# Packing the last 65 keys, turning expert weights by DMA, and reordering the start of the state-space stage in a perceiver block

### What is the reference?

```python
# x: (32, 64, 256)   ctx: (32, 1601, 192)
x = x + cross_attention(layernorm(x), ctx, Wq, Wkv, Wproj, bproj)   # 16 heads of 64, 1601 keys
x = x + state_space(layernorm(x), ...)                              # inner width 512, state 16
x = x + expert_mix(layernorm(x), ...)                               # 8 experts, hidden 1024

# state space, per batch element
x_proj, z = split(x @ W_in.T)
x_conv = silu(conv_b + sum(xp[:, k:k+l] * conv_w[:, k] for k in range(4)))
x_dbl  = x_conv @ W_xproj.T                    # B (16), C (16) and one number for the step size
dt     = clip(softplus(x_dbl[..., -1]), 0.001, 0.1)
h      = clip(exp(clip(dt*A, -20, 0)) * h + clip(dt*B, -10, 10) * x_t, -100, 100)   # 64 steps, h0 = 0
y      = (sum_s h*C) * silu(z) + x_conv * D;   out = y @ W_out.T

# experts: a gate g of shape (batch, 8), here over the 64 positions, mixes the weights
W1 = einsum('be,eoi->boi', g, eW1);  W2 = einsum('be,eoi->boi', g, eW2)
y  = relu(x @ W1.T + g @ eb1) @ W2.T + g @ eb2
```

### What does the change do?

There are three parts.

**Attention.** The last block of keys is packed. The 63 free rows of `lT`'s last block get the high halves of the first 63 rest keys, and the same rows of `yN` hold those keys again; so `lT` against the high half (192 columns, 128 rows) covers low x high of 65 keys and high x high of 63. The high x high product of the remaining two keys and high x low of all 65 go into one product of 192 columns and 67 rows (JX = 67). In place of a product of 384 and one of 192 columns there are two of 192. For this DVE makes two small casts beside the large one, POOL one more cast per batch element, and SP loads the rest keys in four transfers instead of one.

**State space.** The small projection comes ahead of the four quarters of turning, all low halves are POOL's, the spreading is split by what it spreads, the step sizes are worked out in one pass over all four groups straight from PSUM, and the first step of the scan multiplies the input alone, since the state is zero.

**Experts.** The weights are cut into halves by POOL as they lie (`cut`), and turned by two DMA transposes a stage (`turn`, 128x1024 16-bit numbers each); PE, ACT and the column tiles drop out of it.

```diff
+    def cut(self, pool, wnat, st):
+        nat = wnat.rearrange("p e (w h a) -> p h w e a", h=2, a=4)
+        hi, lo = (v.rearrange("p (h w e a) -> p h w e a", h=2, e=E, a=4) for v in self.nat16[st % 2])
+        for h in range(2):
+            pool.tensor_copy(hi[:, h], nat[:, h]).then_inc(self.nat_hi, 1)
+        for h in range(2):
+            pool.wait_ge(self.nat_hi, 2 * st + h + 1)
+            pool.tensor_tensor(lo[:, h], nat[:, h], hi[:, h], ALU.subtract).then_inc(self.nat_lo, 1)
+    def turn(self, sp, st):
+        sp.wait_ge(self.nat_lo, 2 * st + 2)
+        for to, cut in zip(self.W16[st % 2], self.nat16[st % 2]):
+            sp.dma_start_transpose(to, cut).then_inc(self.w_turned[st % 2], 16)
...
-                    sp.dma_start(s[0:JR, 0:CTX], a["ctxR"][be]).then_inc(done, 16)
+                    rest = a["ctxR"][be]
+                    sp.dma_start(s[0:JR, 0:CTX], rest).then_inc(done, 16)
+                    sp.dma_start(s[JR:P, 0:CTX], rest[0:P - JR, :]).then_inc(done, 16)
+                    sp.dma_start(s[0:JR, CTX:2 * CTX], rest).then_inc(done, 16)
+                    sp.dma_start(s[JR:JX, CTX:2 * CTX], rest[P - JR:, :]).then_inc(done, 16)
...
+                    pool.tensor_copy(tail_hi[0:JR, :], s[0:JR, CTX:2 * CTX]).then_inc(hi_cut, 1)
+                    pool.tensor_copy(N_[:, JT, 0:CTX], s[:, 0:CTX]).then_inc(hi_cut, 1)
+                    pool.wait_ge(hi_cut, hi_cuts(K))
+                    pool.tensor_tensor(N_[0:JX, JT, CTX:], s[0:JX, CTX:2 * CTX], tail_hi[0:JX, :], ALU.subtract).then_inc(piece_cut, 1)
...
-                for n in range(JN):
-                    k = P if n < JT else JR
-                    pe.matmul(psO[:, 0:2 * CTX], hT[G % 2][0:k, n, :], yN[b][0:k, n, :], start=(n == 0), stop=False)
-                    ins = pe.matmul(psO[:, 0:CTX], lT[G % 2][0:k, n, :], yN[b][0:k, n, 0:CTX], start=False, stop=(n == JN - 1))
-                ins.then_inc(summed, 1)
+                for n in range(JT):
+                    pe.matmul(psO[:, 0:2 * CTX], hT[G % 2][:, n, :], yN[b][:, n, :], start=(n == 0), stop=False)
+                    pe.matmul(psO[:, 0:CTX], lT[G % 2][:, n, :], yN[b][:, n, 0:CTX], start=False, stop=False)
+                pe.matmul(psO[:, 0:CTX], lT[G % 2][:, JT, :], yN[b][:, JT, 0:CTX], start=False, stop=False)
+                pe.matmul(psO[:, CTX:2 * CTX], hT[G % 2][0:JX, JT, :], yN[b][0:JX, JT, CTX:], start=False,
+                          stop=True).then_inc(summed, 1)
...
+                dve.tensor_copy(ph[G % 2][:, J:J + JX - JR], prob[G % 2][:, J - JX + JR:J])
                 dve.tensor_copy(ph[G % 2][:, 0:J], prob[G % 2]).then_inc(hi_kept, 1)
+                if G >= 2:
+                    dve.wait_ge(lo_turned[G % 2], 16 * (G // 2))
+                dve.tensor_copy(pl[G % 2][:, J:], prob[G % 2][:, JT * P:JT * P + P - JR]).then_inc(tail_kept, 1)
...
                     if g:
                         pe.wait_ge(x_copied, g + 1)
-                        for q in range(3):
-                            turn(g - 1, q)
                         dbl(g - 1)
-                        turn(g - 1, 3)
+                        turns(g - 1)
...
+                spread_dbl(0, 2)
+                dbl(NG - 1)
+                spread_dbl(0, 0)
                 pe.wait_ge(xd_kept, NG)
+                spread_dbl(1, 2)
+                spread_dbl(1, 0)
+                turns(NG - 1)
+                for part in range(2):
+                    spread_dbl(part, 1)
...
                 for g in range(NG):
-                    low(pool, g, (0, 1))
+                    pool.wait_ge(x_hi, g + 1)
+                    for k in range(KD):
+                        ins = pool.tensor_tensor(x16[:, k, :, 1, :], ...)
...
-                low(dve, NG - 1, (2, 3))
-                step_sizes(0, NG - 1)
-                step_sizes(1)
+                small_low(NG - 1)
+                step_sizes()
...
+            for g in range(NG):
+                dve.wait_ge(u_done, g + 1)
+                dve.tensor_scalar(h2[g][:, :], psU[g], Bb[:, g, 0:1], None, ALU.mult).then_inc(h2_done, 1)
             own_c(0)
             own_c(1)
-            for t in range(T):
+            for t in range(1, T):
...
-            for g in range(NG):
-                pool.memset(hs[g][1][:, :], 0.0).then_inc(clipped, 1)
...
+            load_natural(sp, 2)
+            for st in range(1, NST):
+                if st >= 2:
+                    for m in mixed:
+                        sp.wait_ge(m, 4 * (st - 1))
+                room.turn(sp, st)
+                if st + 2 < NST:
+                    load_natural(sp, st + 2)
...
-                        if v % 2 == 0 and st + 1 < NST:
-                            turn_weights(pe, st + 1, v // 2)
...
-                        if v % 2 == 0 and st + 1 < NST:
-                            keep_rows(act, st + 1, v // 2)
```

More of the change, by code:

```diff
@@ L371, in transfers, with hi_cuts @@
         def transfers(part):
-            return 2 if part in (2, 3) else 1
+            return {2: 2, 3: 2, 7: 4}.get(part, 1)
+        def hi_cuts(K):
+            return K + 1 + (K + 1) // PIECES
         def loaded_by(K):
@@ L1157, in _, with turns @@
+                def turns(g):
+                    for q in range(4):
+                        turn(g, q)
                 pe.wait_ge(ss_in, 128)
                 project(0, 0)
-                for g in range(NG + 1):
-                    if g < NG:
-                        project(g, 1)
-                    else:
-                        pe.wait_ge(xd_kept, NG - 1)
-                        pe.wait_ge(zs_done, NG)
-                        pe.wait_ge(spread_set, 1)
-                        spread_dbl(0)
+                for g in range(NG):
+                    project(g, 1)
@@ new lines, in keep_turned, with scale_x @@
+                def keep_turned(g):
+                    for q in range(4):
+                        act.wait_ge(x_turned, 4 * g + q + 1)
+                        act.activation(Xtm[:, g * TB + 2 * q:g * TB + 2 * q + 2, :].rearrange("p a c -> p (a c)"),
+                                       bank(psum, 1 + q % 3).bitcast(F16), ACT.Copy).then_inc(xtm_kept, 1)
+                def scale_x(g):
+                    for k in range(KD):
+                        act.activation(xD[:, k, g * GT:(g + 1) * GT], xs[g % 2][:, k, :], ACT.Copy, scale=Dp[:, k:k + 1])
@@ new lines, in _ @@
+                for g in range(NG):
+                    act.wait_ge(in_done, 2 * g + 2)
+                    act.activation(zs[:, :, g * GT:(g + 1) * GT], psum[:, 2048:].rearrange("p (k n) -> p k n", k=KD),
+                                   ACT.Sigmoid).then_inc(z_sig, 1)
+                    if g:
+                        keep_small(g - 1)
+                        keep_turned(g - 1)
+                    act.wait_ge(taps, 16 * g + 16)
+                    if g >= 2:
+                        act.wait_ge(xd_done, g - 1)
+                        act.wait_ge(x_lo, g - 1)
+                    act.activation(xs[g % 2][:, :, :], xc[:, :, :], ACT.Sigmoid).then_inc(x_sig, 1)
@@ L1272, in small_low, with step_sizes @@
                     dve.tensor_tensor(lo, psum[0:XR, 0:GT].rearrange("p (t b) -> p b t", b=GB), hi, ALU.subtract).then_inc(xd_kept, 1)
[L1274 to L1279 removed]
+                def step_sizes():
+                    spread_out = [bank(psum, 4 + q, NG * T) for q in range(3)]
+                    v = w
+                    dve.wait_ge(abc_done[2], 2)
+                    step(dve.tensor_scalar(v[0], spread_out[2], 0.0, None, ALU.min))
+                    dve.wait_ge(dt_exp, 1)
                     step(dve.tensor_scalar(v[2], v[1], 2.0, None, ALU.add))
@@ L1400, in _ @@
             sp.wait_ge(gate_in, 16 * 7)
+            sp.wait_ge(ln.turned, 6)
+            room.turn(sp, 0)
         @block.vector
         def _(dve):
-            dve.wait_ge(m8_in, 16)
-            dve.wait_ge(cleared, 2)
             def own_c(f):
@@ L1756, in _ @@
                 ins.then_inc(g_mm, 1)
-                turn_weights(pe, 0, 1)
-            @block.scalar
-            def _(act):
-                for j in range(2):
-                    keep_rows(act, 0, j)
         h_done = sem("h_done")
@@ L1804, in _ @@
         def _(pool):
-            make_columns(pool, 1)
-            for st in range(NST):
-                for j in range(2 if st else 0):
-                    cut(pool, st, j)
-                if st + 2 < NST:
-                    make_columns(pool, st + 2)
+            for st in range(1, NST):
+                pool.wait_ge(wnat_in[st % 2], 16 * ((st + 1) // 2))
+                if st >= 2:
+                    pool.wait_ge(w_turned[st % 2], 32 * (st // 2))
+                room.cut(pool, wnat[st % 2][:, :, :], st)
         @block.tensor
@@ L1815, in mix @@
                 n = 4 * st + v
-                pe.wait_ge(lo_cut, 2 * st + v // 2 + 1)
-                steps = [(h, w, g) for h in range(2) for w, g in ((whi, 0), (whi, 1), (wlo, 0))]
```

(2 more changed lines are left out.)

241 lines of the change are left out of this document (84 added, 157 removed).

### Where does the old version spend its time?

One profiled execution on the slowest core, in us unless ns is written; L12 is line 12 of the kernel. 1 busy time (PEld: TensorE's weight loads), 2 busy tenths in 40 slices (PEclk: granted clock), 3 DMA queues, 4 the chain that ended last, 5 costly groups with the idle time before them and its releaser, 6 DMA issues. The chain is left out here.

```text
span 2587.9 us, 59578 instructions
## 1 busy us (share of the span) xinstructions
PE 2456.0 (95%) x23988; PEld 1539.3 (59%) x23988; DVE 1751.5 (68%) x3205; ACT 1203.0 (46%) x2045; POOL 1794.1 (69%) x1483
## 2 busy tenths in 40 slices
PE   5999999999999999999999999999987789899998
PEld 3666666666666666666666666666643222466665
DVE  5666666666666666666666666666648799766665
ACT  3344343333434434443433343343336798556665
POOL 4777777777777787877777777777611599565553
PEclk8999999999999999999999999999999899999999
DMA  7889989989899998989999998989950000021221
GB/s 202 175 181 186 185 184 173 196 171 185 183 182 186 182 183 177 191 171 190 179 189 179 185 184 174 191 175 190 187 125 1 21 1 1 17 76 52 60 60 44
DMA packets 1061507, 373.42 MB, mean 144 GB/s; under 512 B 983824, under 2 KB 1031568, under 8 KB 1061104
## 3 DMA queue, kind: packets, MB, share of 16 engines
q1 hardware_dynamic: 1061232, 369.61, 71.0%
HBM read 122.02 MB, written 4.19 MB: 49 GB/s over the span
## 5 line engine op out<-in xcount | busy, mean ns | idle before, releaser
L570 PE MATMUL psum<-yN,hT 128*128 128x384 f16 (+1 forms) x3328 | 839.2, 327 | 10.6 <-DMA lT<-xT 6.8
L571 PE MATMUL psum<-yN,lT 128*128 128x192 f16 (+1 forms) x3328 | 816.4, 246 | 0.0
L553 PE MATMUL psum<-yT,Q 128*128 128x512 f16 (+2 forms) x4096 | 744.7, 334 | 0.0
L553 PEld LDWEIGHTS psum<-yT,Q 128*128 128x128 f16 x4096 | 377.3, 97 | 374.3 <-issue 87.6
L509 POOL TENSOR_TENSOR pl<-prob,ph 128x1601 f16<-128x1601 f32 x128 | 414.2, 3236 | 223.5 <-DVE ph L855 220.1
L846 DVE TENSOR_REDUCE mx<-psum 128x1 f32<-128x801 f32 (+1 forms) x512 | 500.3, 987 | 88.1 <-PE psum L553 82.3
L509 POOL TENSOR_TENSOR xT<-xT 128x1601 f16<-128x1601 f32 x128 | 413.3, 3229 | 175.6 <-DVE xT L855 129.3
L570 PEld LDWEIGHTS psum<-yN,hT 128*128 128x128 f16 (+1 forms) x3328 | 325.9, 98 | 219.8 <-issue 14.1
L730 ACT ACTIVATE xT<-psum,nb 128x1601 f32<-128x1601 f32 x128 | 204.5, 1597 | 510.9 <-DVE nb L848 497.0
L730 ACT ACTIVATE prob<-psum,nb 128x1601 f32<-128x1601 f32 x128 | 204.4, 1597 | 509.5 <-DVE nb L848 509.5
L571 PEld LDWEIGHTS psum<-yN,lT 128*128 128x128 f16 (+1 forms) x3328 | 326.5, 98 | 6.3
(11 more groups left out here) (195 smaller groups left out, 3329.3 us busy)
## 6 DMA issues: line engine op xcount, KB each, us to landing
stage<-in_ctxN SPq DMA_DIRECT2D x96, 384.0 KB
wnat<-in_WF SPq DMA_DIRECT2D x31, 512.0 KB, 4.2
stage<-in_ctxT SPq DMA_DIRECT2D x32, 400.5 KB
stage<-in_ctxT SPq DMA_DIRECT2D x64, 200.2 KB
stage<-in_ctxT SPq DMA_DIRECT2D x32, 400.0 KB
stage<-in_ctxT SPq DMA_DIRECT2D x64, 200.0 KB
OT<-Oh SPq DMA_TRANSPOSE x256, 2.9
Q<-in_WkS SPq DMA_DIRECT2D x8, 256.0 KB, 8.0
```

The costliest lines, as they stand in the source:

```text
L553: ins = pe.matmul(psS[:, lo:hi], Q[p % 2][:, q, b, tt * P:(tt + 1) * P], yT[b][:, y, lo:hi], start=False, stop=(n == 3))
L570: pe.matmul(psO[:, 0:2 * CTX], hT[G % 2][0:k, n, :], yN[b][0:k, n, :], start=(n == 0), stop=False)
L571: ins = pe.matmul(psO[:, 0:CTX], lT[G % 2][0:k, n, :], yN[b][0:k, n, 0:CTX], start=False, stop=(n == JN - 1))
```

### How fast was the old version?

| | us |
|---|---|
| median of 3 runs (lowest, highest) | 2590.12 (2586.37, 2592.65) |
| the profiled execution | 2589.71 |
| its span in the trace | 2587.9 |
| attention, to about | 1918 |
| projection, convolution and step sizes | 1918 to 2030 |
| scan and its end | 2030 to 2257 |
| experts | 2257 to 2588 |

### What did the forecast say?

PE was taken to lead most attention steps with POOL close behind, and PE's mixing-step spacing to count in the experts. 2589.7 + 6 (attention) - 10.3 (state space and scan) - 19.1 (experts) = 2566 us; own range 2552 to 2582, asked 2548 to 2587.

### Did it help?

Change in run time: -0.94%.

The changed kernel took 2564.94 us (median of 4, 2561.6 to 2568.42) beside 2589.43 us for the kernel before on the same chip: ratio 0.9906, 95% interval 0.9893 to 0.9919. The forecast was 2566. Its profiled execution took 2562.79 us, span 2561.0. The total hides that the forecast's terms were off in both directions.

The account below looks back on a forecast made before the run.

Parts of the forecast that it names:

- at t = 14, 15 and 1 DVE itself is late: 3 x 0.16 = 0.48: Attention: where DVE does not wait for PE, the two small casts add 0.16 us per step, 0.48 together.
- the 200 waits: Attention: DVE's maximum waited 200 times for PE's score in some 219 steps, on average 0.37 us, hiding the casts there.
- 7 x 0.07 = 0.49: Attention, t = 7 to 13: the 2-column cast delays the large cast and POOL's `pl` by 0.07 us a step, accumulating.
- 8 of 16 steps, 10.4: Attention: narrower last products save PE 0.081 us, counted only where PE alone ends the step: -10.4 us.
- SP's issues, +1: Attention: SP's three more load issues per batch element, 0.54 us each, mostly coincide with lateness already counted: +1 us.
- The mechanism of the port: Attention: DVE and POOL share one SBUF port pair as an exclusive lock; whoever issues first blocks the other.
- the prediction's signs: Attention signs of being right included the large cast near 1.9 us beside POOL and the 63-column one under 0.15.
- rival B: Attention: the small cast loses the port to POOL's `pl`, stalling DVE each step: 710 us, total 3276; chance 0.03.
- Rival A: Attention: PE leads in every step, so 20.6 us come whole and casts cost nothing: 2539 us; chance 0.10.
- The turns begin at 1999.5 ... 1.3 less in each of three groups: State space: `dbl` fills PE's 2.80 us idle before the turns, so `Xtm` copies end 1.3 us earlier per group: -3.9.
- The step sizes and what lies around them: State space: the second pass of 4.6 us goes, the wider first pass costs 1.1 more: -3.5 us.
- The term 18.1 for the mixing steps: Experts: without PE's weight turns, 14 even mixing steps save 6.2 us and the other 35 save 11.9.

### Why was the prediction right, and where it was not?

**Total.** -23.4 forecast, -24.5 measured by the medians and -26.9 by the profiled executions. That the total fits so well is in part luck, errors that cancel: attention came out over 10 us better than its term, the experts 5 and the state-space stage 3 worse.

**Attention.** The failing step is "at t = 14, 15 and 1 DVE itself is late: 3 x 0.16 = 0.48". Against the kernel without casts there is nothing at t = 1 (7.63 us in both), 0.06 at t = 14, and at t = 15 the changed kernel is even 0.3 us faster, since that step takes up lateness gathered before it. The step rests on a misread row: the 200 waits are of single maxima, and the stretch holds 244 steps, not 219. Counted by step, 11 of 15 steps t = 14 had such a wait, so DVE was mostly not late there, and besides t = 15 and 1 they were missing at t = 2 and 7 to 9. The other half of the term, 7 x 0.07 = 0.49 gathered between t = 7 and 13, was somewhat small: the table has 0.71 there, of which t = 15 gives 0.30 back. In all the casts cost 0.5 us a pair, 7.9 us where the sum had 15.5. The gain was forecast as 8 of 16 steps, 10.4; without casts it is 12.1, with them 9.5, because a POOL round level with PE's, 6.9 us, does not hold PE back: at t = 7 to 10 without casts each step shrinks by 0.06 to 0.09. SP's issues, +1, are not distinguishable from nothing. The mechanism of the port was right (the wait for POOL's subtraction moved to the cast of two columns, so the large one did not stay near 1.9 us, as the prediction's signs had it), and rival B was right about what happens when POOL is first; what it had not foreseen is that the price is the rest of POOL's instruction.

Rival A is refuted: narrower products never gave 20.6, with or without casts.

**State space.** "The turns begin at 1999.5 ... 1.3 less in each of three groups" came about in itself: from the start of the small projection to the end of the wait for `Xtm` there are now 1976.85 - 1968.68 = 8.17 us, and before it was 9.5 from the start of the wait in its place. But from one projection to the next (1958.41 to 1981.86 before, 1953.18 to 1976.85 now) the group grew from 23.45 to 23.67 us, because the clock fell during the products that follow the wait of 2.22 us: 1.7 us for each of two groups, more than the 1.3 gained. The step left out, a term put at nothing, was to ask which clock PE has after the new wait. The step sizes and what lies around them gave 5.9 us instead of 3.5: from DVE's last product `xs` to the scan's first product 21.4 us before and 15.5 after. I had not counted that the last group's turns now run beside DVE's chain. The single pass itself costs about 1.4 us more than the first pass did, where I took 1.1; its reciprocal alone went from 1.35 to 1.75 us.

**Scan.** -2.9 forecast, -3.3 measured.

**Experts.** The two prices were right, 2.90 to 2.46 and 2.36 to 2.03, and the experiment with PE's turns kept shows that they are the whole gain. The term 18.1 for the mixing steps came out as 13.5. In a quiet block 2.2 are gained where the sum has 18.1 for 49 even steps, 2.6 for the seven of a block: its eighth interval, which goes from `apply2` to the next half, grew from 2.64 to 2.79. The rest is single longer steps in which PE waits for no engine that the trace shows (3.51 where a quiet block has 2.88, for example); between profiles of the same experts the mixing steps took 291.2 to 294.3 us. What makes them was not settled. They are rarer in the kernel before, whose DMA share over the experts is 0.21, but also in the one with PE's turns kept, whose share is 0.55 against 0.58 in the changed kernel. That the added DMA traffic delays PE's instructions, and PE's turns leave room for it, would fit, but was not tested. The kernel with doubled DMA turns does not speak for it: its steps of 4 and 5 us all have a wait for the turned weights or half the clock.

### What carries over to other kernels?

A small instruction added to an engine that is not the bound costs what it makes late, not its duration (here 7.9 us for 512 casts), and an engine that waits anyway (here ACT, four microseconds a step) takes the same work for nothing. When a wait of TensorE is removed, look where the next one is and which clock it leaves behind; waiting for each bank by itself, instead of for all, took both. And when a total comes out as forecast, make the ledger by stage before believing the reasons.

### What did the runs show of the hardware?

- A DVE cast of 2 or 63 columns waits for a POOL subtraction between numbers in SBUF as a large one does: 0.4 us on average for 2 columns, 0.90 for 63 at a bad place, against 0.10 or less from its start to the next instruction's when POOL is not in the way. A maximum read from PSUM (0.98 us) and ACT's copies (0.21 and 0.24 us) ran beside a POOL subtraction undisturbed. The order of issue decides: 0.16 us ahead of POOL the same cast cost 0.10.
- After 2.2 us of idling, behind a stretch of short products, the granted clock fell to half for 3.4 us; with 0.38 us, or with the gap filled, it stayed. It also stayed through 2.80 us of idling behind a stretch of long 32-bit products in the kernel before.
- Two DMA turns of 128x1024 16-bit numbers took SP 2.6 to 3.8 us to issue and landed 4.4 to 7.5 us after the first issue; with a second round behind them it was 8.9 to 13.5.
